# A post-norm decoder block whose x and context are handed over in a second layout, by channel, with the high and low parts split on GpSimd

**Profiler page.** How to read it: one execution, slowest core, us unless ns; L and a number is a source line. 1 busy time by engine, 2 the same in 40 slices (tenths; PEclk the granted TensorE clock), 3 DMA queues, 4 the chain that set the end, 5 groups by cost and what they waited for, 6 DMA issues and landing times.

```text
span 1196.1 us, 30394 instructions
## 1 busy us (share of the span) xinstructions
PE 1099.9 (92%) x8920; PEld 866.4 (72%) x8920; DVE 844.4 (71%) x3450; ACT 826.4 (69%) x2952; POOL 189.9 (16%) x214
## 2 busy tenths in 40 slices
PE   3578999999999999999999999999999999999984
PEld 3467687877868687786868778686877778786763
DVE  4636767677867767777776778777677777768564
ACT  3557777687766768676776867677686767776561
POOL 2020112020211202021120202112020211201011
PEclk9798999999999999999999999999999999999997
DMA  8560706034070703406070340707034070700000
GB/s 262 64 84 14 98 2 86 22 50 59 13 93 0 88 18 49 58 13 93 0 95 11 49 58 13 93 0 96 10 50 57 13 93 0 89 9 10 2 9 10
DMA packets 95445, 57.94 MB, mean 48 GB/s; under 512 B 5872, under 2 KB 94192, under 8 KB 95344
## 3 DMA queue, kind: packets, MB, share of 16 engines
q1 hardware_dynamic: 94912, 56.92, 32.1%
q10 hardware_dynamic: 432, 0.01, 0.0%
HBM read 40.13 MB, written 16.78 MB: 48 GB/s over the span
## 4 chain that ended last, share of the span: by engine, by line
PE 69%; DVE 15%; issue 9%; DMA 3%; ACT 1%; SPq 1%; DVEq 1%; POOL 0%; POOLq 0%
PE proj_bank L835 13%; PE probsT_bank L964 10%; PE score_bank L954 10%; PE proj_bank L927 9%; PE proj_bank L843 9%; PE out_bank L994 8%; DVE masked L722 5%; PE out_bank L1006 3%; PE proj_bank L850 3%; PE score_bank L940 3%; DVE probsT L732 3%; DMA k_st<-parts_dram 2%; DVE neg_max L722 2%; PE proj_bank L827 1%; DVE ln_s L639 1%
## 5 line engine op out<-in xcount | busy, mean ns | idle before, releaser
L554 ACT ACTIVATE probs<-masked,neg_max 128x128 f32<-128x128 f32 (+1 forms) x1024 | 458.8, 451 | 273.3 <-DVE neg_max L722 254.6
L732 DVE COPY probsT<-probsT_bank 128x384 f32<-128x384 f32 x512 | 283.2, 553 | 25.2 <-issue 16.6
L964 PE MATMUL probsT_bank<-ident,probs 128*128 128x128 f32 x1536 | 252.7, 280 | 10.9 <-ACT probs L554 6.6
L722 DVE CUSTOM_DVE_ANT_0 masked<-score_bank,mask 128x128 f32<-128x128 f32 (+1 forms) x512 | 160.8, 352 | 123.4 <-PE score_bank L940 120.4
L722 DVE CUSTOM_DVE_ANT_0 masked<-score_bank,alibi 128x128 f32<-128x128 f32 (+1 forms) x512 | 161.1, 352 | 113.7 <-PE score_bank L954 111.2
L964 PEld LDWEIGHTS probsT_bank<-ident,probs 128*128 128x128 f32 x1536 | 175.7, 142 | 64.4 <-issue 39.7
L554 ACT ACTIVATION_READ_ACCUMULATOR probs<-masked,neg_max 128x1 f32 x1024 | 194.5, 190 | 0.0
L994 PE MATMUL out_bank<-probsT,v 128*32 128x256 f32 (+3 forms) x2048 | 166.5, 335 | 0.7 <-DVE probsT L732 0.7
L954 PE MATMUL score_bank<-k,q 64*128 64x128 f32 (+1 forms) x1024 | 118.5, 349 | 26.2 <-DVE neg_max L722 24.0
L994 PEld LDWEIGHTS out_bank<-probsT,v 128*32 128x32 f32 (+1 forms) x2048 | 88.8, 122 | 62.5 <-issue 29.3
L927 PE MATMUL proj_bank<-wo_s,y2T 128*128 128x256 f32 x512 | 121.5, 382 | 0.0
(11 more groups left out here) (111 smaller groups left out, 2003.7 us busy)
## 6 DMA issues: line engine op xcount, KB each, us to landing
parts_dram<-parts SPq DMA_DIRECT2D x32, 384.0 KB, 3.3
q_st<-parts_dram SPq DMA_DIRECT2D x96, 128.0 KB, 5.6
k_st<-parts_dram SPq DMA_DIRECT2D x96, 128.0 KB, 9.8
x_in<-in_x SPq DMA_DIRECT2D x16, 256.0 KB, 4.3
c_in<-in_ctx SPq DMA_DIRECT2D x16, 256.0 KB, 4.4
out<-y_out SPq DMA_DIRECT2D x16, 256.0 KB, 10.8
k<-in_wk SPq DMA_DIRECT2D x1, 1024.0 KB, 9.2
v<-in_wv SPq DMA_DIRECT2D x1, 1024.0 KB, 11.3
```

The source lines that it names most:

```text
L554: done = nc.scalar.activation(probs[:, t % 2, lo:hi], masked[:, t % 2, lo:hi], ACT.Exp, bias=neg_max[:, t % 2, q:q + 1], scale=-1.0, accum ...
L722: done = nc.vector.tensor_tensor_reduce(out=masked[:, t % 2, lo:hi], in0=score_bank[t % 2][:, lo:hi], in1=(mask1 if kind == 1 else alibi[: ...
L732: nc.vector.tensor_copy(probsT[:, copy_slot(t - 2)], probsT_bank[t % 2][:, 0:SC]).then_inc(turned_copied, 1)
L964: done = nc.tensor.transpose(probsT_bank[s][:, c * P:(c + 1) * P], probs[:, s, c * P:(c + 1) * P], ident[:])
```

**Timings so far.**

- median of 3 runs: 1198.7 us (1196.11 to 1199.35)
- the profiled execution: its own time, and its span: 1198.16 us, 1196.1 us
- TensorE (PE) matmuls busy: 1099.9 us, 92% of the span
- VectorE (DVE) / ScalarE (ACT) / GpSimd (POOL) busy: 844.4 (71%) / 826.4 (69%) / 189.9 us (16%)
- mean granted TensorE clock: 0.983
- the chain that ended last, by engine: PE 69%, DVE 15%, issue 9%, DMA 3%, ACT 1%
- HBM traffic: 40.13 MB read, 16.78 MB written, 48 GB/s over the span

**Task.**

```python
x = layernorm(x + self_attention(x))           # 16 heads of 16, rotary, causal
x = layernorm(x + cross_attention(x, ctx))     # 16 heads of 64, causal with ALiBi
x = layernorm(x + int8_linear(x))              # rows scaled by max|x|/127 and rounded
# self_attention:  qkv = x @ W_attn + b_attn            (256 -> 768)
# cross_attention: q = x @ Wq + bq; k = ctx @ Wk + bk; v = ctx @ Wv + bv   (256 -> 1024 each)
```

**Patch.** The host also hands over x and the context transposed (`xT`, `cT`; the context by token is no longer handed over). They are loaded into `xT_raw` and `cT_raw`. GpSimd writes the high part with a copy and the low part with a subtraction. The units `xT` and `ctxT` are gone from the table, and with them eight transposes per element on TensorE, two copies on ScalarE and two subtractions on VectorE. x by token is still loaded for the residual. Every second unit still takes the same bank, since two units are gone. The split of the context waits until TensorE is done with the units `v3` and `k3`, that of x until `vv` is done; it is x of two elements ahead.

```diff
 UNITS = [
-    (9, "v1", -1), (10, "q2", -1), (11, "xT", 1), (12, "k2", -1), (13, "qq", 1), (14, "q3", -1),
+    (9, "v1", -1), (10, "q2", -1), (12, "k2", -1), (13, "qq", 1), (14, "q3", -1),
...
-    (21, "k3", -1), (22, "ctxT", 0), (23, "o1", 0), (29, "x1T", 0),
+    (21, "k3", -1), (23, "o1", 0), (29, "x1T", 0),
 ]
...
-LOOP_FROM, LOOP_TO = 3, NB - 1
+LOOP_FROM, LOOP_TO = 3, NB - 2
...
             sp.dma_start(ident[:], ident_in).then_inc(ident_loaded, 16)
+            sp.dma_start(xT_raw[:], tiles(xT_in[0])).then_inc(xT_loaded, 16)
             sp.dma_start(x_in[:], tiles(x[0])).then_inc(x_loaded, 16)
...
+                if there(i + 2):
+                    wait_alone(sp, xT_split, 2 * (i + 1) + 2)
+                    sp.dma_start(xT_raw[:], tiles(xT_in[i + 2])).then_inc(xT_loaded, 16)
                 if there(i):
                     if there(i - 1):
-                        wait_taken(sp, i, "ctxT", back=1)
-                    sp.dma_start(c_in[:], tiles(ctx_in[i])).then_inc(c_loaded, 16)
+                        wait_alone(sp, cT_split, 2 * (i - 1) + 2)
+                    sp.dma_start(cT_raw[:], tiles(cT_in[i])).then_inc(cT_loaded, 16)
...
+            def split(halves, raw, loaded, steps, b):
+
+                wait_alone(pool, loaded, 16 * b + 16)
+                nc.gpsimd.tensor_copy(halves[0][:], raw[:]).then_inc(steps, 1)
+                wait_alone(pool, steps, 2 * b + 1)
+                nc.gpsimd.tensor_tensor(halves[1][:], raw[:], halves[0][:].bitcast(f32), ALU.subtract
+                                        ).then_inc(steps, 1)
+
+            split(xT_hl, xT_raw, xT_loaded, xT_split, 0)
...
                 if there(i):
+
+                    if there(i - 1):
+                        wait_done(pool, i, "v3")
+                        wait_done(pool, i, "k3")
+                    split(cT_hl, cT_raw, cT_loaded, cT_split, i)
                     deviation(0, i)
+                if there(i + 2):
+
+                    wait_done(pool, i, "vv")
+                    split(xT_hl, xT_raw, xT_loaded, xT_split, i + 2)
...
-                if what == "xT":
-                    pe.wait_ge(x_loaded, 16 * (i + 1) + 16)
-                    done = turn(pb, x_in)
-                elif what in ("qq", "kk"):
-                    operand("xT")
+                if what in ("qq", "kk"):
+                    if what == "qq":
+                        wait_alone(pe, xT_split, 2 * (i + 1) + 2)
...
-                elif what == "ctxT":
-                    pe.wait_ge(c_loaded, 16 * i + 16)
-                    done = turn(pb, c_in)
...
                     if what == "k0":
-                        operand("ctxT", back=0 if isinstance(i, int) and i == 0 else 1)
+                        wait_alone(pe, cT_split, 2 * (i if isinstance(i, int) and i == 0 else i - 1) + 2)
```

More of the change, by code:

```diff
@@ L162, in wait, with build @@
     engine.wait_ge(sem, value)
-def build(nc, x, ctx_in, w_attn, bqk, bqk_swapped, bv1, w_proj, b_proj, wq, bq, wk, bk, wv, bv, wo, bo,
+def build(nc, x, xT_in, cT_in, w_attn, bqk, bqk_swapped, bv1, w_proj, b_proj, wq, bq, wk, bk, wv, bv, wo, bo,
           wf, wf_scale, bf, ident_in, rel_in, mask_in, rope_in, rope_col_in, out):
@@ L216, in build @@
         x_in = sb("x_in", [P, QT, C])
-        c_in = sb("c_in", [P, QT, C])
+        xT_raw = sb("xT_raw", [P, KC, T])
+        cT_raw = sb("cT_raw", [P, KC, T])
         xT_hl = [sb(f"xT_{n}", [P, KC, T], f32r) for n in "hl"]
@@ L289, in build @@
         x_loaded = sem("x_loaded")
-        c_loaded = sem("c_loaded")
+        xT_loaded = sem("xT_loaded")
+        cT_loaded = sem("cT_loaded")
+        xT_split = sem("xT_split")
+        cT_split = sem("cT_split")
         parts_ready = sem("parts_ready")
@@ L296, in build @@
         resid3_ready = sem("resid3_ready")
-        xT_high = sem("xT_high")
         high_ready = sem("high_ready")
@@ L356, in wait_taken, with wait_done @@
             wait_alone(engine, proj_taken[n], before + 1)
+        def wait_done(engine, i, what, back=0):
+            n, before = bank_use(i, what, back)
+            wait_alone(engine, proj_full[n], before + 1)
         def tiles(ap):
@@ L381, in body @@
                 if there(i + 1) and there(i):
-                    wait_taken(sp, i, "xT", back=1)
                     sp.wait_ge(resid1_ready, i + 1)
                     sp.dma_start(x_in[:], tiles(x[i + 1])).then_inc(x_loaded, 16)
+                if there(i + 2):
+                    wait_alone(sp, xT_split, 2 * (i + 1) + 2)
+                    sp.dma_start(xT_raw[:], tiles(xT_in[i + 2])).then_inc(xT_loaded, 16)
                 if there(i):
                     if there(i - 1):
-                        wait_taken(sp, i, "ctxT", back=1)
-                    sp.dma_start(c_in[:], tiles(ctx_in[i])).then_inc(c_loaded, 16)
+                        wait_alone(sp, cT_split, 2 * (i - 1) + 2)
+                    sp.dma_start(cT_raw[:], tiles(cT_in[i])).then_inc(cT_loaded, 16)
                 if there(i + 1):
@@ L499, in unit @@
                 pb = proj_bank[bank_n]
-                if what == "xT":
-                    act.wait_ge(full, before + 1)
-                    nc.scalar.copy(xT_hl[0][:], pb[:].rearrange("p (k t) -> p k t", k=KC)).then_inc(xT_high, 1)
-                elif what == "vv":
+                if what == "vv":
                     act.wait_ge(full, before + 1)
@@ L527, in unit @@
                     done.then_inc(taken, 1)
-                elif what in ("ctxT", "x1T"):
+                elif what == "x1T":
                     act.wait_ge(full, before + 1)
-                    dst = cT_hl[0] if what == "ctxT" else x1T_hl[0]
-                    nc.scalar.copy(dst[:], pb[:].rearrange("p (k t) -> p k t", k=KC)).then_inc(high_ready, 1)
+                    nc.scalar.copy(x1T_hl[0][:], pb[:].rearrange("p (k t) -> p k t", k=KC)).then_inc(high_ready, 1)
                 elif what == "xqT":
@@ L659, in unit @@
                 halves = pb[:].rearrange("p (q c) -> p q c", q=QT)
[L660 to L667, removed]
+                if what == "x1T":
+                    high, low = x1T_hl
+                    dve.wait_ge(high_ready, i + 1)
                     nc.vector.tensor_tensor(low[:], halves, high[:].bitcast(f32), ALU.subtract).then_inc(taken, 1)
@@ L753, in body @@
                                                     ).then_inc(out_taken, 1)
-                    for what in ([u for u in units_at(i, t - 1) if u in ("xT", "ctxT", "x1T")]
-                                 + [u for u in units_at(i, t) if u not in ("xT", "ctxT", "x1T")]):
+                    for what in ([u for u in units_at(i, t - 1) if u == "x1T"]
+                                 + [u for u in units_at(i, t) if u != "x1T"]):
                         unit(i, what)
@@ L1065 @@
     arrays = {
-        "x": a["x"], "ctx": a["ctx_1024"], "w_attn": np.concatenate([w_attn[:, :2 * C], shared_rows(w_attn[:, 2 * C:], 1)], 1),
+        "x": a["x"], "xT": a["x"].transpose(0, 2, 1), "cT": a["ctx_1024"].transpose(0, 2, 1), "w_attn": np.concatenate([w_attn[:, :2 * C], shared_rows(w_attn[:, 2 * C:], 1)], 1),
         "bqk": b_attn[:2 * C].reshape(4, P).T,
```

**Outcome.** Run time went up by 0.58%.

The changed kernel takes 1204.68 us (median of 8 runs, 1201.41 to 1212.3) against 1199.17 us for the kernel before beside it: a ratio of 1.0058, with a 95% interval of 1.0033 to 1.0084. It is slower by half a per cent, where 1182 us was forecast.

A forecast was written before the change was run, and what follows sets the result against it. TensorE was taken to bound the kernel, busy for 92% of the span. Savings of 1.33 us per element, about 21 us for 16, with four fifths (17 us) kept, gave 1182 us, range 1174 to 1194 us.

The forecast's parts named there:

- the transposes of x: Four TensorE transposes per element, just ahead of the next scores; their removal was to save 0.43 us per element.
- the wait for its low part: TensorE's projection of x starting 0.72 us, not 0.25 us, after the probabilities' transposes began; 0.47 us per element to go.
- the transposes of the context: Four TensorE transposes per element, of the same length as those of x; their removal was to save 0.43 us more.
- The copies on ScalarE and subtractions on VectorE that go: Two copies and two subtractions removed; claimed to shorten the chain only where those engines hold it; no size given.
- GpSimd's four operations: Added per element on 128x512 tiles, 1.36 us each, after step 21 and the first norm's moments; should stay off the path.
- The rival: GpSimd's copies and subtractions slow VectorE or delay the first norm's deviation, 1.5 us per element, about 1202 us; slower: 0.05.
- A fifth of the gain: Shorter TensorE steps soon wait for mask, exp and copy of the head in flight; four fifths kept, 17 us.
- The extra transfer: Another 256 KB load at the start, ahead of the weights; claimed it may cost about 1 us.

**Why the prediction was wrong.**

**The main cause: ScalarE's loop came to lie at a place in its program where every jump back is followed by a wait for instructions.** The forecast was 1182 us and the kernel took 1204.7 us. With 16 idle instructions ahead of ScalarE's loop, and nothing else altered, the changed kernel took 1181.8 us; the kernel before, with ScalarE's loop pushed to the same unlucky place by 249 such instructions, took 1236.0 us instead of 1200.0 us, 18.3 us of that at its start. The stall is 1.40 to 1.61 us long in the changed kernel, it stands between two exps of one head at the start of each of the loop's 10 repeats, and it makes the period (the time of one element in the loop) 70.81 us instead of 68.75 us. That is 20.6 of the 22.9 us. The profiled execution is the fastest of the changed kernel's eight; the slowest, 1212.3 us, had a mean granted TensorE clock of 0.975 and not 0.983.

Each step of the prediction in turn:

- *TensorE bounds the kernel here, and the transposes of x, the wait for its low part and the transposes of the context are worth 1.33 us per element.* Right. In the changed kernel's timeline the three gains are 0.44, 0.48 and 0.44 us. With the two losses repaired (16 idle instructions ahead of ScalarE's loop, the residual sum put back in front of the split of x), the period was 1.44 us shorter than before (68.25 against 69.69 us). That this is near 1.33 us is in part luck: in one body of this repaired kernel beside the same body before (68.35 against 69.84 us), the three gains are 1.33 us, the start of the repeat gives 0.53 us that nobody forecast (a wait for VectorE that is gone, see the next step), and later waits take back 0.37 us.
- *The copies on ScalarE and subtractions on VectorE that go shorten the chain only where those engines hold it.* This is the step that failed. It took work that goes from an engine to be worth nothing at worst; measured against the same body with ScalarE's loop moved, the stall cost TensorE 1.94 us in one repeat of the loop, and even against the kernel before, which had a wait for VectorE at this place, 1.18 us. For taking instructions out also moves all that follows in that engine's program: seven copies went from ahead of the loop, its first instruction moved from number 588 to 581, and the instruction that is late after each jump is number 585, four on. Nothing in the trace of the kernel before pointed to ScalarE, which had no such stall, but it did show one of the kind: VectorE stood still for 1.41 to 1.68 us with the releaser "issue" once in each of its 11 repeats, and TensorE lost 0.3 to 0.6 us to it each time:

```profile
566.99 0.56 DVE L732 COPY probsT<-probsT_bank 128x384 f32<-128x384 f32 x1 [1.68 <-issue]
567.69 0.52 PE L964 MATMUL probsT_bank<-ident,probs 128*128 128x128 f32 x3 [0.54 <-DVE probsT L732]
```

The start of VectorE's loop moved by seven instructions too, by the trace, and there the change gained: in the kernel with both repairs VectorE's stall at the start of a repeat is 0.55 to 0.74 us, in front of a mask, and TensorE does not wait for it. So part of the way to 1173.9 us, below the 1182 us forecast, was a gain that nobody forecast. No run moved VectorE's loop alone; that its place is the reason is not shown.

- *GpSimd's four operations, 5.5 us per element, stay off the path.* Half right. They took 3.8 us, and TensorE waited for a split only once, 2.7 us at the start. But the split of x stands ahead of the residual sum, which therefore ran 1.9 us later, beside VectorE's output of the first norm: that pair of operations took 1.73 us instead of 0.71 us, and the scores of step 30 waited for the row maximum behind it. The forecast asked whether the readers of the new results would wait, and not what the old work behind them on the same engine would run into.
- *The rival: GpSimd slows VectorE by 1.5 us per element, and the time ends at 1202 us.* VectorE was slowed, though by the old sum that was pushed back and not by the copies and subtractions themselves, and with a third of the size: 0.50 us of the body whose two timelines were laid side by side, 0.50 us of the period and 7.9 us of the time once ScalarE no longer stalled (1181.8 to 1173.9 us with the sum put back in front). Alone it is not what made the kernel slower: with the sum put back in front and nothing else, the kernel still took 1202.8 us.
- *A fifth of the gain is lost to the wait for the head in flight.* About right. In the changed kernel a loss of this kind shows at step 16, 0.24 us, where TensorE comes early and waits for the row maximum; with both repairs this and smaller ones come to 0.37 us in one body. Allowed for were 0.27 us.
- *The extra transfer costs 1 us at the start.* The first element was 3.9 us later, the second 3.9 us earlier than before; what makes up these two was not taken apart. Outside the repeats the change gains some 8 us in all: the changed kernel's span is 3.5 us longer, with 11.3 us lost in ten periods.

That the stall is a wait for instructions is inferred, from five things: its releaser is "issue"; it stands only behind the loop's jumps; it comes and goes with the place of the loop in the program and nothing else; the packets of the instruction queue go with it (78 before, 127 with the stall, 77 once the loop was moved, 135 when the stall was brought into the kernel before); and in the changed kernel's trace the first instruction behind the jump is late as well, 2.4 to 2.7 us after the jump in each repeat, where it comes 0.24 to 0.27 us after it in the kernel before and with the loop moved by 16. Most of that first wait is hidden, since ScalarE then has to wait for the row maximum anyway. The Trainium skill, "Runtime: NRT & Kernel Launch", section "Instruction fetch mechanics", says that a taken branch whose target is outside the pages at hand forces a fetch before execution can go on. The runs here agree: the instruction behind the jump came at 2.4 to 2.7 us with the stall and at 0.24 to 0.27 us without. The same section of the Trainium skill also says that instructions come in blocks of 16 KiB; here a packet of that queue holds 8.2 KB (1.04 MB in 127 packets), and how many packets make up one block no run here shows.

What makes a place unlucky is not shown. ScalarE stalled with its loop at numbers 581 and 837 of its program and not at 588 and 597. The repeats of the loop see 10 packets of the instruction queue each, on average, where ScalarE stalls, and 5 where it does not; with five more in each repeat, and with the first instruction behind the jump late as well, it may be that not one late piece but the whole loop is fetched anew in every repeat at one place and kept at another. No run tells the two apart.

For the pair of norm operations the Trainium skill, "SBUF — State Buffer", section "Who interferes with whom", has a rule: VectorE and GpSimd share one pair of ports, and an operation that takes it holds it to its end while the other waits. The trace agrees: the pair ends 0.16 us after GpSimd's sum does (557.46 and 557.30), and is back at 0.71 us without the sum beside it.

**What to carry to other kernels.**

When a change takes instructions out of an engine's program or adds some, look at the head of its hardware loop after the change: a stall with the releaser "issue" at the same instruction of every repeat, and more packets on the instruction queue, are the signs, and a few idle instructions ahead of the loop may be worth more than the change (22.9 us here). The move can also help, as it seems to have done on VectorE here, and then the change is credited with a gain that is not its own. When work is added to an engine that is off the path, follow the old work that it pushes back: see what it will now run beside. Repair the largest stall first, for a stall can hide what another repair is worth: the same reordering gave 1.9 us beside the stall, not clear of the spread, and 7.9 us without it.

**What the runs showed of the hardware that was not expected.**

- Where a loop begins in an engine's program can cost more than the work in question: 1.40 to 1.72 us of stall on ScalarE in each repeat, and 2.06 us of the period (70.81 against 68.75 us).
- Such a stall can cost a second time, by the clock: after TensorE had stood idle 1.5 us at the loop's head, its granted clock was at the lower level, 1.2 GHz, for the next 3.4 us in 7 of 10 repeats of one profile (once in another with nearly the same stall), and those elements took 71.7 to 72.1 us, the others 70.1 to 70.5 us.
- 249 semaphore increments at the start of ScalarE's program put its first transfer off from 0.73 to 18.14 us, 70 ns each (17.41 us / 249), and the first element by 18.3 us.
